# Four fewer steps between query blocks and key blocks in a two-layer Mamba/attention/mixture-of-experts kernel

## The chip, the cores and the metric

The kernel runs on one core of one Trainium2 chip, as one program. The metric is the device time in microseconds (us) of one execution, taken as the median of several runs.

## What is computed

Two layers on 2 x 1024 tokens of 128 numbers. The first has a clipped state-space scan in both directions and a mixture of 8 experts; the second, in which the change lies, has attention with 16 heads of 8 dimensions and a mixture of 64 experts with 8 chosen per token. Cut to the second layer, each with its input `x` already normalised:

```python
q, k, v = split_heads(x @ Wq + bq), split_heads(x @ Wk + bk), split_heads(x @ Wv + bv)
energy = einsum('bhqd,bhkd->bhqk', q, k) + bias_table[clip(i - j + N - 1)]
att = softmax(energy / (sqrt(C) * temp))
attention = (att @ v) @ Wp + bp
rw = top-8 routing weights per token over 64 experts
routed = sum_e rw[t, e] * ((silu(x @ Wg[e].T) * (x @ Wu[e].T)) @ Wd[e].T)
out = x0 + attention + routed + shared_expert(x)
```

## The kernel before

The instruction streams of the five engines are written out by hand, each in its own function, and they meet only by semaphores. The second layer's attention and its experts run interleaved in one loop over steps, which every engine's function walks through in the same way (`for step in range(STEPS)`, L498 for SyncE's queue, L793 for ScalarE, L1178 for TensorE, L1623 for VectorE).

Attention is done twice over. A **query block** (one step: a head, one of 8 query tiles, one half of the keys, both batches) is two matmuls of `query_scores` (L1050) into two of three PSUM banks, and two reductions of `largest` (L1538) on VectorE, which find each query's maximum. There are 16 steps to a head and `BLOCKS` = 256 in all. When a head's 16 steps are through, its maxima are joined (`both_halves`, L1546), turned by TensorE (`maxima_turned`, L1108), split into three bf16 parts (`maxima_parts`, L1551), written by SyncE's queue to the DRAM tensor `d_nm` (`maxima_rows`, L486) and read back from there as three extra rows of the query matrix `Qs` (`maxima_stacked`, L491). In the program's names both `Qs` and `Ks` are parts of `arena`. A **key block** then computes the scores again, with the keys on the partitions and the maximum subtracted by those extra rows: `key_scores` (L1073) on TensorE into two banks, `exponentials` (L751) on ScalarE, and `with_v` (L1097) on TensorE, which gathers products and sums in bank 4. After a head's 16 key blocks VectorE copies bank 4 (`products_copied`, L1565), TensorE turns it (`products_turned`, L1114) and VectorE divides (`divide`, L1570). The biased corner of a block is added from a table `corner_p` in six small matmuls (L1069 in a query block, L1094 in a key block); its slices for the heads to come are fetched by DMAs of ScalarE's queue (`load_corner`, L391), one for the queries' side at `step % 16 == 4` and one for the keys' side after a head's last key block.

Key block number `step - LAG` belongs to step `step`. The first key block of head n, block 16n, is sent to TensorE at the end of step 16n + LAG - 1 (outside of the experts' part, through `while sent <= min(block + 2, BLOCKS - 1)`), and waits for the read-back of the maxima:

```python
if i == 0:
    pe.wait_ge(nm_in[n % 2], 32 * (n // 2 + 1))
```

The maxima of head n are parted on VectorE in step 16n + 18, and SyncE's queue issues the write there and the read-back at step 16n + 19.

From step `PAIRS_FROM` = 100 to `PAIRS_TO` = 196 each step also carries one pair of routed experts' tiles (`pair`, L1169, and `rows_turned`, `gate_up_pair`, `down_pair` below it; `hidden_pair` on VectorE; `rows_back`, `gate_tanh`, `products_out` on ScalarE). GpSimd stores their results to `d_ys` (L610). When all 96 pairs are stored and the weights are ready, GpSimd gathers the experts' rows back, one indirect DMA for each of 16 token tiles and 8 choices, 128 in all (`gather`, L590 to L594); ScalarE scales them (`scaled`, L780, its instruction on L786) and VectorE sums them (`routed`, L1604). How many of these have been put into the loop by a step is told by `routed_step` (L120); it counts in steps and doesn't contain `LAG`. What isn't done by the loop's end follows the last key block, after the final projection. A gather for tile t waits until tile t - 6 was summed (six buffers).

The two helpers `alone` (L92) and `two_buffers` (L87) tell by the step whether a key block runs outside the experts' part, and then with two pairs of banks.

Of the kernel before, what the change touches and what calls it, by code (L numbers as in the profile page):

```python
# [67 lines left out]
PAIRS = MT // 2  # L68
YBUFS = 6
SQUARED = 10  # L70
LAG = 28
BLOCKS = HEADS * QT * 2
STEPS = BLOCKS + LAG
PAIRS_FROM, PAIR_STEPS = 100, 96
# [12 lines left out]
def two_buffers(block):  # L87

    return not PAIRS_FROM <= block + LAG < PAIRS_TO + 2


def alone(block):  # L92

    first = block - block % 2 + LAG
    return first >= PAIRS_TO + 2 or LAG <= first < PAIRS_FROM - 3

# [6 lines left out]
def numbered_units():  # L103

    units = {}
    for step in range(STEPS + 6):
# [3 lines left out]
        if step % 16 == 2 and 0 < step // 16 <= HEADS:  # L110
            units["maxima", step // 16 - 1] = len(units)
        if (step - LAG) % 16 == 4 and step - LAG > 16:
            units["products", (step - LAG) // 16 - 1] = len(units)
    return units
# [1613 lines left out]
```

## Time and profile before

| | us |
|---|---|
| median of the runs | 1134.95 |
| lowest and highest of the three runs | 1125.5, 1136.37 |
| the profiled execution, its own time | 1137.7 |
| span of the profiled execution | 1135.9 |
| TensorE busy | 939.8 |
| VectorE busy | 914.2 |
| ScalarE busy | 748.7 |
| GpSimd busy | 474.4 |

The span runs from the first to the last instruction that the profiler saw; the execution's own time holds 1.8 us around it. Times in the rows are counted from the start of the span. The attention loop begins at about 485 us; step 100 at about 654 us; step 196 at about 960 us.

### The profile page before, as it was taken

The page shows a single profiled execution, that of the slowest core. Times are in us where ns is not written, and L with a number is a line of the kernel's source. Part 1 is how long each engine was busy: PE and PEld are TensorE (multiplying, and loading weights), DVE is VectorE, ACT ScalarE, POOL GpSimd, SP SyncE. Part 2 cuts the span into 40 slices and gives each one's busy share as a digit, 9 for nine tenths or more (in the row PEclk, how much of TensorE's full clock was granted, in tenths as well). Part 3 has the DMA queues.
Part 4 walks back from the last instruction along what each step waited for, and adds up shares of the span by engine and source line. Part 5 has one row for each costly group of instructions (what it writes and reads, how often), then busy time and mean ns, then how long its engine had stood idle before and what let it go on. Part 6 is the DMA issues. An engine that isn't in the chain of part 4 may idle for free.

```text
span 1135.9 us, 19053 instructions
## 1 busy us (share of the span) xinstructions
PE 939.8 (83%) x5806; PEld 575.0 (51%) x5806; DVE 914.2 (80%) x1954; ACT 748.7 (66%) x1495; POOL 474.4 (42%) x506
## 2 busy tenths in 40 slices
PE   4743499999999889886888899999999999887770
PEld 2421388888888775542222256666665655222130
DVE  6799959999999956767999868777877877998623
ACT  5797478888888325310776666666666766877982
POOL 0159900000000501277776534444343432777775
PEclk9767689999999997896899999999999999998995
DMA  8800022211221210461585356676677665242322
GB/s 289 322 24 7 8 66 59 72 56 57 62 67 22 56 30 38 128 137 52 79 154 134 72 144 195 177 198 201 196 187 189 192 172 122 70 66 59 60 66 62
DMA packets 95021, 123.49 MB, mean 109 GB/s; under 512 B 17427, under 2 KB 69611, under 8 KB 94891
## 3 DMA queue, kind: packets, MB, share of 16 engines
q1 hardware_dynamic: 65421, 72.49, 22.4%
q0 software_dynamic: 18432, 44.07, 12.5%
q10 hardware_dynamic: 11070, 5.73, 6.2%
q8 instruction: 48, 0.79, 0.3%
q14 instruction: 50, 0.41, 0.1%
HBM read 79.49 MB, written 43.13 MB: 108 GB/s over the span
## 4 chain that ended last, share of the span: by engine, by line
PE 47%; DVE 18%; POOL 9%; issue 6%; ACT 6%; DMA 3%; ACTq 0%; POOLq 0%; SPq 0%
POOL arena L594 9%; DVE arena L1311 8%; PE psum L1154 7%; PE psum L1105 7%; PE psum L915 6%; PE psum L1165 5%; PE psum L1061 4%; DVE nmh L1544 4%; ACT arena L655 4%; DVE arena L1314 3%; PE psum L1086 3%; PE psum L1143 3%; PE psum L980 2%; DMA d_x<-xsT,slots 2%; PE psum L1069 1%
## 5 line engine op out<-in xcount | busy, mean ns | idle before, releaser
L1544 DVE TENSOR_REDUCE nmh<-psum 128x1 f32<-128x512 f32 x512 | 328.8, 685 | 70.8 <-PE psum L1061 57.7
L655 ACT ACTIVATE arena<-arena,ABC 128x256 f32<-128x256 f32 x608 | 254.5, 496 | 50.2 <-PE psum L915 27.7
L915 PE MATMUL psum<-arena 128*128 128x256 f32 x1024 | 232.9, 387 | 15.7 <-DVE arena L1314 9.0
L1311 DVE SCALAR_TENSOR_TENSOR arena<-arena,decay 128x512 f32<-128x512 f32 x302 | 211.8, 740 | 16.4 <-ACT arena L655 16.0
L915 PEld LDWEIGHTS psum<-arena 128*128 128x128 f32 x1024 | 196.7, 195 | 45.2 <-DVE arena L1314 13.4
L583 POOL DMA_INDIRECT d_xs<-xsT,slots x128 | 125.3, 979 | 81.1 <-issue 42.9
L594 POOL DMA_INDIRECT arena<-d_ys,slots x128 | 125.9, 983 | 41.1 <-issue 38.4
L1061 PE MATMUL psum<-arena 51*128 51x512 bf16 x512 | 103.7, 398 | 34.5 <-DVE nmh L1544 32.0
L610 POOL DMA_DIRECT2D d_ys<-xsT x96 | 69.3, 722 | 142.4 <-ACT xsT L778 136.1
L1314 DVE TENSOR_SCALAR arena<-arena 128x512 f32<-128x512 f32 x304 | 114.5, 416 | 0.0
L567 POOL DMA_INDIRECT xnT<-d_y,slots x16 | 17.5, 1096 | 230.1 <-issue 230.1
L1086 PE MATMUL psum<-arena 51*128 51x512 bf16 x512 | 94.3, 391 | 11.7 <-ACT p_more L757 6.2
L1061 PEld LDWEIGHTS psum<-arena 51*128 51x128 bf16 x512 | 27.6, 94 | 129.9 <-DVE nmh L1544 119.3
L757 ACT ACTIVATE arena<-psum,small 128x1024 f32<-128x1024 f32 x64 | 71.3, 1115 | 28.5 <-PE psum L1086 19.8
L757 ACT ACTIVATE silu_g<-psum,small 128x1024 f32<-128x1024 f32 x64 | 71.4, 1115 | 27.9 <-PE psum L1086 15.5
L757 ACT ACTIVATE up<-psum,small 128x1024 f32<-128x1024 f32 x64 | 71.2, 1113 | 22.6 <-PE psum L1086 22.6
L757 ACT ACTIVATE p_more<-psum,small 128x1024 f32<-128x1024 f32 x64 | 71.2, 1112 | 22.1 <-PE psum L1086 22.1
L600 POOL DMA_DIRECT2D arena<-d_xs x96 | 53.3, 556 | 53.8 <-PE psum L1143 51.3
L1105 PE MATMUL psum<-silu_g,V 128*9 128x512 f32 x256 | 68.9, 617 | 6.9 <-DVE w_gu L1568 6.9
L562 POOL DMA_INDIRECT d_x<-xsT,slots x16 | 66.7, 4168 | 8.1 <-issue 4.6
L1086 PEld LDWEIGHTS psum<-arena 51*128 51x128 bf16 x512 | 24.1, 94 | 89.9 <-issue 47.7
L1105 PE MATMUL psum<-up,V 128*9 128x512 f32 x256 | 68.9, 618 | 0.0
(257 smaller groups left out, 1545.8 us busy)
## 6 DMA issues: line engine op xcount, KB each, us to landing
arena<-in_w SPq DMA_DIRECT2D x192, 152.0 KB, 3.3
d_xs<-zeros SPq DMA_DIRECT2D x50, 256.0 KB, 2.1
arena<-d_xs POOLq DMA_DIRECT2D x96, 128.0 KB, 3.4
d_ys<-xsT POOLq DMA_DIRECT2D x96, 128.0 KB, 3.2
corner_p<-d_runs ACTq DMA_DIRECT2D x27, 192.0 KB, 6.9
w_gu<-in_w_gu SPq DMA_DIRECT2D x13, 256.0 KB, 2.6
up<-in_w_gu SPq DMA_DIRECT2D x12, 256.0 KB, 2.7
d_parts<-arena SPq DMA_DIRECT2D x6, 512.0 KB, 2.7
```

The source lines that it names most:

```text
L583: pool.indirect_dma_start(d_xs, bass.IndirectOffsetOnAxis(ap=slots[:, t, k:k + 1], axis=0), xn1[:, t, :], None).then_inc(scattered, 16)
L594: pool.indirect_dma_start(ybuf[t % YBUFS][k], None, d_ys, bass.IndirectOffsetOnAxis(ap=slots[:, t, k:k + 1], axis=0)).then_inc(y_in[t % YB ...
L655: last = sc.activation(of_state(w, c), both_ways(w, h), ACT.Copy, scale=ABC[:, 1, c:c + 1])
L757: sc.activation(Pt[block % 4], psum[:, first:first + 1024].rearrange("p (a n) -> p a n", a=2), ACT.Exp, scale=inv).then_inc(p_ready, 1)
L915: last = pe.matmul(bank[5 + v % 2][:, 2 * h * P:2 * (h + 1) * P], diagC[:, c, :], of_state(w, c), start=(c == 0), stop=(c == CH - 1))
L1061: last[b] = pe.matmul(out[b], Qs[rows, n * LEN + q * P:n * LEN + q * P + P], Ks[rows, n * LEN + a * 512:n * LEN + a * 512 + 512], start=Tr ...
L1086: last = pe.matmul(bank[first + b], Ks[rows, n * LEN + kt * P:n * LEN + kt * P + P], Qs[rows, n * LEN + h * 512:n * LEN + h * 512 + 512], ...
L1105: last = pe.matmul(bank[4][r:r + HD + 1, :], V[:, b * QT + kt, n, :], Pt[block % 4][:, b, :], start=(kt == 0), stop=(kt == QT - 1))
L1154: last = pe.matmul(bank[6][0:I1, m * PW + a * P:m * PW + (a + 1) * P], m_w[:, p % WBUFS, a, m * I1:(m + 1) * I1], m_xT[p % 2][:, a * P:(a ...
L1311: dve.scalar_tensor_tensor(cur, prev, decay[:, 0:1], cur, ALU.mult, ALU.add).then_inc(step, 1)
L1314: dve.tensor_scalar(cur, cur, -H_MAX, H_MAX, ALU.max, ALU.min).then_inc(step, 1)
L1544: dve.tensor_reduce(nmh[:, n % 2, b * QT + q, a:a + 1], bank[(2, 3, 5)[u % 3]].rearrange("p (a n) -> p a n", a=1), X, ALU.max, negate=True ...
```

## The change

One number: `LAG` goes from 28 to 24. Every key block, and all that is tied to it (exponentials, products, the copying and dividing of a head's products, the keys' side of the corner loads), moves four steps ahead of where it stood against the query blocks. The loop has 280 steps in place of 284. The experts' pairs, the queries' corner loads, the maxima and their way through DRAM, and `routed_step` are tied to the step itself and stay where they were.

```diff
--- before.py
+++ after.py
@@ -68,7 +68,7 @@
 PAIRS = MT // 2
 YBUFS = 6
 SQUARED = 10
-LAG = 28
+LAG = 24
 BLOCKS = HEADS * QT * 2
 STEPS = BLOCKS + LAG
 PAIRS_FROM, PAIR_STEPS = 100, 96
```

On TensorE at the start of the attention loop, from the turning of head 0's maxima (L1112, step 18) on: L1061 is a query block's matmul, L1069 its corner, L1086 a key block's matmul, L1105 the product with V. Before:

```order
L1112 MATMUL psum<-ident,nmc 16x128
L1061 MATMUL psum<-arena 128x512 x2
L1069 MATMUL psum<-corner_p,flipped 128x128 x6
L1061 MATMUL psum<-arena 128x512 x14
L1086 MATMUL psum<-arena 128x512 x4
L1061 MATMUL psum<-arena 128x512 x6
L1086 MATMUL psum<-arena 128x512 x4
```

After:

```order
L1112 MATMUL psum<-ident,nmc 16x128
L1061 MATMUL psum<-arena 128x512 x2
L1069 MATMUL psum<-corner_p,flipped 128x128 x6
L1061 MATMUL psum<-arena 128x512 x6
L1086 MATMUL psum<-arena 128x512 x4
L1061 MATMUL psum<-arena 128x512 x6
L1086 MATMUL psum<-arena 128x512 x4
```

Between the maxima's turning and the first key block stand now the query blocks of steps 19 to 22 in place of 19 to 26 (8 matmuls in place of 16).

On VectorE, from the last part of head 1's maxima (L1563, step 34) on: L1544 is the maximum of a query block, L1568 `products_copied`, L1575 and L1578 `divide`, L1549 `both_halves` of the next head. Before:

```order
L1563 TENSOR_TENSOR nmT<-nmr,nmT 16x128
L1544 TENSOR_REDUCE nmh<-psum 128x1 x22
L1568 COPY w_gu<-psum 128x512
L1544 TENSOR_REDUCE nmh<-psum 128x1 x4
L1549 TENSOR_TENSOR nmc<-nmh 128x16
L1544 TENSOR_REDUCE nmh<-psum 128x1 x2
L1575 RECIPROCAL rec<-psum 128x16
L1578 TENSOR_TENSOR xnT<-psum,rec 128x16x8
```

After:

```order
L1563 TENSOR_TENSOR nmT<-nmr,nmT 16x128
L1544 TENSOR_REDUCE nmh<-psum 128x1 x14
L1568 COPY w_gu<-psum 128x512
L1544 TENSOR_REDUCE nmh<-psum 128x1 x6
L1575 RECIPROCAL rec<-psum 128x16
L1578 TENSOR_TENSOR xnT<-psum,rec 128x16x8
L1544 TENSOR_REDUCE nmh<-psum 128x1 x6
L1549 TENSOR_TENSOR nmc<-nmh 128x16
```

The copy of head 0's products follows 7 steps after the maxima's parting in place of 11, and the division stands ahead of the joining of the next head's maxima, not in the same step with it.

On ScalarE, from the exponentials of key blocks 8 and 9 on: L757 is an exponential, each of one key block, and L392 the load of the queries' corner at step 36. Before:

```order
L757 ACTIVATE silu_g<-psum,small 128x1024
L757 ACTIVATE up<-psum,small 128x1024
L392 DMA corner_p<-d_runs 128x3x256
L757 ACTIVATE arena<-psum,small 128x1024
L757 ACTIVATE p_more<-psum,small 128x1024
```

After:

```order
L757 ACTIVATE silu_g<-psum,small 128x1024
L757 ACTIVATE up<-psum,small 128x1024
L757 ACTIVATE arena<-psum,small 128x1024
L757 ACTIVATE p_more<-psum,small 128x1024
L757 ACTIVATE silu_g<-psum,small 128x1024
L757 ACTIVATE up<-psum,small 128x1024
L392 DMA corner_p<-d_runs 128x3x256
L757 ACTIVATE arena<-psum,small 128x1024
```

The queries' corner load of step 36 now stands behind four more exponentials, since step 36 is that of key block 12 in place of 8. SyncE's and GpSimd's instructions stand as they stood.

## Rows read from the trace of the kernel before

**Rows 1.** The chain of waits, its end (start us, us, what):

```profile
962.69 1.04 POOL arena L594
...
1126.33 2.50 DMA arena<-d_ys,slots
1129.55 1.76 ACT arena L786 x6
```

**Rows 2.** L594, the gathers: instruction, and what GpSimd waited for ahead of them:

```profile
L594 POOL DMA_INDIRECT arena<-d_ys,slots x128: 948/952/1472, 962.7 to 1126.3; - x128
...
  issue: 38.4, 126
...
  DVE resid L1614: 0.3, 1
```

**Rows 3.** Windows: us and count of busy PE, PEld, DVE, ACT, POOL; clock, DMA share, GB/s:

```profile
529.60:542.10 12.50, 6.05 (x23) 1.34 (x22) 11.12 (x18) 1.77 (x2) 9.56 (x10) 0.50 0.18 54
542.10:548.80 6.70, 5.40 (x26) 1.01 (x26) 5.20 (x9) 4.40 (x5) 5.07 (x6) 0.59 0.16 49
547.70:571.50 23.80, 20.81 (x159) 5.56 (x155) 22.32 (x39) 17.13 (x17) 18.02 (x20) 1.00 0.72 102
692.00:742.00 50.00, 49.21 (x379) 30.40 (x378) 39.57 (x76) 34.38 (x64) 20.42 (x32) 1.00 0.69 191
1001.60:1005.00 3.40, 3.38 (x16) 1.13 (x12) 2.73 (x7) 1.99 (x3) 2.55 (x3) 0.50 0.24 59
```

**Rows 4.** Timeline of VectorE (start us, us, what, idle before it):

```profile
538.36 1.29 DVE L1544 TENSOR_REDUCE nmh<-psum 128x1 f32<-128x512 f32 x2 [0.17 <-PE psum L1061]
...
554.56 8.96 DVE L1544 TENSOR_REDUCE nmh<-psum 128x1 f32<-128x512 f32 x14
```

**Rows 5.** Timeline of TensorE, query blocks of steps 38, 39, 55, 71 and 87:

```profile
557.94 0.39 PE L1061 MATMUL psum<-arena 51*128 51x512 bf16 x2 [0.44 <-DVE nmh L1544]
...
559.24 0.39 PE L1061 MATMUL psum<-arena 51*128 51x512 bf16 x2
...
583.04 0.39 PE L1061 MATMUL psum<-arena 51*128 51x512 bf16 x2
...
606.82 0.39 PE L1061 MATMUL psum<-arena 51*128 51x512 bf16 x2
...
630.60 0.39 PE L1061 MATMUL psum<-arena 51*128 51x512 bf16 x2
```

**Rows 6.** Timeline of SyncE's queue, heads 1 to 4: reads of d_nm, and one write:

```profile
556.16 0.59 SPq L495 DMA_DIRECT2D arena<-d_nm  x2
...
581.95 0.56 SPq L495 DMA_DIRECT2D arena<-d_nm  x2
...
603.62 0.56 SPq L495 DMA_DIRECT2D arena<-d_nm  x2
...
626.02 0.34 SPq L489 DMA_DIRECT2D d_nm<-nmT  x1
627.48 0.59 SPq L495 DMA_DIRECT2D arena<-d_nm  x2
```

**Rows 7.** Timeline of ScalarE's queue, the queries' corner load at step 84:

```profile
626.49 0.37 ACTq L392 DMA_DIRECT2D corner_p<-d_runs  x1
```

**Rows 8.** DMA queues in 627.48:631.5 us (packets, MB, share of 16 engines):

```profile
q10 hardware_dynamic: 329, 0.17, 53.4%
```

**Rows 9.** The same, queue q1 in 560.1:560.9, 584.4:585.2, 607.8:609.2, 631.5:632.2:

```profile
q1 hardware_dynamic: 98, 0.10, 41.1%
...
q1 hardware_dynamic: 92, 0.09, 41.3%
...
q1 hardware_dynamic: 142, 0.11, 31.5%
...
q1 hardware_dynamic: 54, 0.01, 8.2%
```

**Rows 10.** The same, queue q1 in 1067.1:1068.7, where head 15's rows are read:

```profile
q1 hardware_dynamic: 54, 0.01, 3.5%
```

## The prediction

> **What bounds the kernel now.** I read the chain of waits first, from its end. The last thing in it is the return of the routed experts' rows: from 962.69 us on it follows GpSimd's gathers, then the landing of the last one and ScalarE's scaling of it [rows 1]. The gathers' own line says how tightly: 128 of them start between 962.7 and 1126.3 us, 1.28 us apart, and all that GpSimd waited for VectorE's freeing of a buffer in that stretch is 0.3 us [rows 2]. So from step 196, where the last pair is stored, to the end the time is 128 gathers and their landing, about 173 us, whatever the attention does beside them, as long as it ends earlier. The closing stretch of key blocks, which the change shortens, runs beside the gathers.
>
> What sets the end is thus the moment at which the loop reaches step 196. Of the way there I read windows. In the experts' part (steps 100 to 196) TensorE is busy 49.21 of 50 us at full clock [rows 3]; its work there stays the same, 96 pairs, 96 query blocks and 96 key blocks. Between about step 32 and step 100 VectorE is the bound: 22.32 of 23.8 us busy for a head's 16 steps, TensorE 20.81 [rows 3]. Before the first key block VectorE and TensorE hand each other banks at half clock (0.50): 1.45 us per step, with VectorE idle 0.17 us at each [rows 3, 4].
>
> So the question is only what happens to steps 20 to 100.
>
> **The change part by part.** *(a) Four steps change their kind.* Steps 24 to 27 get key blocks. What they cost is known from the steps in which key blocks begin now: steps 28 to 31 take the 6.7 us from 542.1 to 548.8, most of it at half clock [rows 3]. After the change steps 24 to 27 take these 6.7 us (in place of 4 x 1.45 = 5.8), and steps 28 to 31 run as later ones do, at full clock with VectorE without a pause, 4 reductions of 0.64 us (8.96 / 14) for two steps [rows 4], that is 5.1 us in place of 6.7. The sum is 6.7 + 5.1 - 5.8 - 6.7 = -0.7 us. A step with both blocks is no dearer than a step with a query block alone, since VectorE sets the pace of both. The bounds are -1.6 (the clock comes up sooner) and +3 (it comes up one stretch of 3.4 us later).
>
> *(b) The first key block of a head comes four steps nearer to the read-back of its maxima.* This is the wait that the change can lay open. The read-back is issued at step 16n + 19, the key block that needs it will be asked for at the end of step 16n + 23 in place of 16n + 27. For heads 1 to 4, which start before step 100, the reads are issued at 556.16, 581.95, 603.62 and 627.48 us [rows 6]. Undisturbed such a read is quick: that of head 15 is issued and its 54 packets all come within 1.6 us [rows 10]. But in these heads it isn't undisturbed. ScalarE's queue issues the queries' corner load 1 us ahead of it (626.49 against 627.48 us) [rows 6, 7], and for the next 4 us the hardware queues show only q10, 329 packets of that load, and none of q1, SyncE's own [rows 8]; the read's 54 packets stand in the 0.7 us after that [rows 9]. It is the same in each of the four heads: the packets come up to 560.9, 585.2, 609.2 and 632.2 us [rows 9], 3.3 to 5.6 us after the issue. At present nobody notices, since the key block is due 4 steps later, at some 565, 589, 613 and 637 us (6 us, 4 steps of 23.8 / 16, after the times below).
>
> TensorE has the query block of step 16n + 23 behind it at 559.24, 583.04, 606.82 and 630.60 us, plus 0.39 each [rows 5]. It would then stand until the packets are in: 1.3, 1.8, 2.0 and 1.2 us, 6.3 together. Behind the waiting key block TensorE has the next query blocks in its order, so VectorE, the bound here, runs dry after what lies in the three banks. TensorE's own slack against VectorE, 0.44 us at every second step [rows 5], takes some of it off; the way from the last packet to the semaphore, and the fact that the corner load now stands behind the exponential of a block with a corner of its own, put about as much on again. I take 6.2 us. The bounds are 0 (the read slips ahead of the corner load) and 6.3 + 4 x 0.9 = 9.9 (the corner load starts 0.5 us later, 0.4 us for the semaphore, no slack). In the experts' part the steps are twice as long ((960 - 654) / 96 = 3.2 us) and the wait isn't reached: 4 steps are 12.6 us there. For head 0 no corner load of ScalarE stands ahead of the read (the first is that of step 36), so I count no wait. Heads 12 to 15 begin beside the gathers, where a wait of the same size costs nothing.
>
> A rule of the Trainium skill speaks against this stall. "DMA: Bandwidth & Descriptors", section "Queues, rings and completion order", says that each DMA engine goes round the queue rows that have work, a packet at a time, so a small read on one queue would not stand behind a large load on another. By it the read would land about 1.6 us after its issue, before TensorE asks. The trace disagrees, with 329 packets of q10 against none of q1 in 4 us [rows 8]; wherever the read is held, it is held until the corner load is nearly through.
>
> *(c) Work that spreads out.* A head's product copy and division come four steps earlier on VectorE, away from the joining and parting of the next maxima, and the six small matmuls of the keys' corner come right behind those of the queries. VectorE idles 1.5 us in a head's 16 steps [rows 3]; a part of that, 0.35 us a head, may go. For four heads -1.4 us, with bounds of 0 and -4.
>
> *(d) The clock.* A pause of 2 us in TensorE's work, next to the small ones, can drop it to half clock: at 1001.6 us it stands at 0.50 for 3.4 us, after several waits of 0.3 to 0.8 us for VectorE, and is then busy all of it [rows 3]. A step at full clock holds 20.81 / 16 = 1.3 us of TensorE's work [rows 3], so 3.4 us at half clock put it 1.7 us behind, less 0.4 of slack: 1.3 us for each drop. With four stalls I expect one or two drops, +2.0 us; bounds 0 and 5.2.
>
> *(e) The end.* Four key blocks fewer after step 256 let the attention end some 5 us (4 x 1.3) earlier. Its place is beside the gathers, so this is worth nothing. The scalings and sums left over for after the loop rise from 37 to 40 on ScalarE; there too the last gather comes later than they do.
>
> Sum: -0.7 + 6.2 - 1.4 + 2.0 = +6.1 us at step 100, carried unchanged through the experts' part and the gathers. The profiled execution takes 1137.7 us by its own time (span 1135.9); it would take 1143.8. The median of the runs is 1134.95, 2.75 lower, so I forecast 1134.95 + 6.1 = 1141 us, 0.5% slower. A measurement of this kernel tells about 1% (11.3 us) from no change, so the forecast lies inside what counts as the same.
>
> **The rivals.** *No stall.* The read gets ahead of the corner load, which the change puts up to half a microsecond later on ScalarE, or the two queues share after all as the quoted rule has it. Then (b) and (d) fall away and -0.7 - 1.4 = -2.1 us remain: 1133 us. Not slower. For it speaks only that half microsecond against a lead of 1.0 us; against it, that the same order shows in all four heads.
>
> *The clock falls in each stall, and the corner load moves with the key blocks.* Then (b) is 9.9 and (d) 5.2: -0.7 + 9.9 - 1.4 + 5.2 = +13 us, 1148 us. It decides if each stall is over 2 us and TensorE stays at half clock after it, as it did for 3.4 us at 1001.6.
>
> *The closing stretch does count.* If ScalarE's exponentials and scalings in the tail held up the gathers through the six buffers, four key blocks fewer would bring up to 4 x 1.3 us, with (a) and (c) some 7 us: 1128 us. Against it stands the 0.3 us that GpSimd waited for a freed buffer [rows 2].
>
> **How the numbers follow.** The forecast (+3 to +9 us, 1138 to 1144) gets 0.52, no stall 0.22, the greater stall with the clock 0.18, the closing stretch 0.08. The range for 8 in 10 leaves out half of the last and some of the third, and must hold the scatter of the runs, which for the kernel before went from 1125.5 to 1136.37: 1130 to 1149. Faster by over 1% (under 1123.6) needs the last case and more: 0.03. Slower by over 1% (over 1146.3) is most of the third case and a little of the first: 0.15. The rest, 0.82, is within 1%.
>
> **What would show it.** In the trace after, the gathers' first start should lie about 6 us later than 962.7 and their last start the same amount later than 1126.3. In heads 1 to 4 TensorE should have an idle time of 1 to 2 us before the first key-block matmul at step 16n + 23, ended by a DMA or by nothing the profile can name, and VectorE one as long in the next step. The granted clock should show 0.50 once or twice between 550 and 650 us. The attention's last product should lie about as late as now, or a microsecond later, not 5 us earlier. The prediction is wrong if a head's 16 steps before step 100 still take 23.8 us or less, if the experts' part takes more than 1 us more or less than now, or if GpSimd waits between gathers.

## The result

The changed kernel takes 1143.70 us (median of 20 runs, 1133.71 to 1148.79) against 1134.37 us for the kernel before (20 runs, 1121.8 to 1136.4): 0.94% slower by the ratio of the runs, 1.0094 with a 95% interval of 1.0064 to 1.0124. The forecast was 1141 us, 0.5% slower, in a range of 1130 to 1149. The way and the cause were right. The size was two thirds of what the medians moved by and well under half of what the loop had lost by step 100 (6.1 against 15.0 us), and three of the four terms of the sum were off, one of them in its sign.

The times of either kernel fall into two groups some 11 us apart (before: 1122 to 1126 and 1133 to 1136; after: 1134 to 1139 and 1143 to 1149). As far as one profile of the lower group shows, the difference arises before the attention loop; see the last section. So what follows compares stretches of the loop.

**The profile after.** TensorE's timeline, the first key block of heads 1 to 4, with the idle time before it in brackets:

```profile
556.12 0.39 PE L1061 MATMUL psum<-arena 51*128 51x512 bf16 x2
560.01 1.04 PE L1086 MATMUL psum<-arena 51*128 51x512 bf16 x4 [3.50 <-DMA arena<-d_nm]
...
590.91 0.61 PE L1086 MATMUL psum<-arena 51*128 51x512 bf16 x2 [4.57 <-DMA arena<-d_nm]
...
619.02 0.61 PE L1086 MATMUL psum<-arena 51*128 51x512 bf16 x4 [1.82 <-DMA arena<-d_nm]
...
644.14 0.61 PE L1086 MATMUL psum<-arena 51*128 51x512 bf16 x4 [1.59 <-DMA arena<-d_nm]
```

These are the waits that [rows 5] didn't yet have: TensorE is through with the query block of step 39 and stands until the maxima of head 1 are back. Together 11.5 us. The list of waits for TensorE sums all of them, those of heads 12, 13 and 15 too (us in total, times, longest):

```profile
PE psum L1086 <- DMA arena<-d_nm: 14.5, 7, 4.6
```

The queues at the same place, to be read beside [rows 6, 7]. SyncE's timeline:

```profile
551.21 0.32 SPq L489 DMA_DIRECT2D d_nm<-nmT  x1
552.64 0.58 SPq L495 DMA_DIRECT2D arena<-d_nm  x2
553.26 5.11 SPq L380 DMA_DIRECT2D arena<-d_parts  x8
```

ScalarE's queue:

```profile
552.23 0.39 ACTq L392 DMA_DIRECT2D corner_p<-d_runs  x1
```

The DMA queues in the 4.6 us after the read's issue (552.64 to 557.2), to be read beside [rows 8]: nothing of q1.

```profile
q10 hardware_dynamic: 275, 0.14, 78.5%
q0 software_dynamic: 32, 0.07, 4.7%
```

The corner load is only 0.41 us ahead of the read now (0.99 us in head 4 before), and the read is held all the same. And the clock: two stretches after the two longest waits, and the experts' part, which answers to [rows 3]; columns as there, the granted clock is the third number from the end.

```profile
559.30:569.50 10.20, 8.86 (x38) 1.44 (x38) 5.49 (x9) 4.92 (x5) 7.76 (x9) 0.50 1.07 173
590.00:600.20 10.20, 8.68 (x38) 1.45 (x38) 5.30 (x9) 4.73 (x5) 7.76 (x9) 0.50 0.87 188
692.00:742.00 50.00, 49.25 (x381) 30.55 (x381) 39.65 (x76) 34.43 (x64) 20.41 (x32) 1.00 0.70 192
```

TensorE is at half clock for 10.2 us after each of the two, busy nearly all of it, and VectorE, busy 22.32 of 23.8 us before, has 5.49 us of work in 10.2. The gathers, beside [rows 2]:

```profile
L594 POOL DMA_INDIRECT arena<-d_ys,slots x128: 947/952/1284, 974.3 to 1135.1; - x128
...
  DVE resid L1614: 0.3, 1
```

They start 11.6 us later than before and still run without a pause.

**Where the time went.** VectorE's first reduction of step 0 and of step 100 give the length of the first hundred steps. Before:

```profile
485.80 1.29 DVE L1544 TENSOR_REDUCE nmh<-psum 128x1 f32<-128x512 f32 x2 [0.66 <-PE psum L1061]
...
654.78 1.29 DVE L1544 TENSOR_REDUCE nmh<-psum 128x1 f32<-128x512 f32 x2 [2.73 <-PE psum L1061]
```

After:

```profile
483.53 0.69 DVE L1544 TENSOR_REDUCE nmh<-psum 128x1 f32<-128x512 f32 x1 [0.66 <-PE psum L1061]
...
667.51 0.69 DVE L1544 TENSOR_REDUCE nmh<-psum 128x1 f32<-128x512 f32 x1 [2.33 <-PE psum L1061]
```

169.0 us before, 184.0 after: +15.0. The same reading of VectorE's timeline at other steps, for this kernel and those of the experiments (us; each stretch from the first reduction of one step to that of the other):

| steps | before | after | corner_step5_24 | busy_24 | stack_wait_24 |
|---|---|---|---|---|---|
| 20 to 32 | 18.3 | 17.4 | 17.2 | 18.2 | 18.1 |
| 39 to 40 (head 1's wait) | 1.25 | 4.94 | 1.25 | 4.34 | 2.62 |
| 40 to 48 | 11.6 | 14.2 | 12.1 | 12.1 | 12.1 |
| 48 to 64 (head 2) | 23.8 | 30.9 | 24.0 | 29.4 | 30.1 |
| 64 to 80 (head 3) | 23.8 | 25.3 | 24.0 | 27.2 | 25.2 |
| 80 to 96 (head 4) | 23.8 | 25.1 | 24.0 | 24.8 | 26.2 |
| 104 to 184 | 252.4 | 251.8 | 251.4 | 251.4 | 251.8 |
| 184 to 196 | 37.0 | 36.2 | 36.2 | 36.2 | 36.2 |

For the profiled pair the whole account is: +15.0 to step 100, -1.1 to step 196, -2.8 for the gathers (from first to last start 160.8 us against 163.6; the other runs spread from 161.0 to 162.8 with either lag, so most of this is probably chance), and -2.3 ahead of the loop: +8.8, the difference of the spans (1144.7 and 1135.9).

### The profile page after: what moved, and what is told of

The parts are those of the page before. It is cut to its first block, busy times and chain, and to the rows that moved or that the text cites. A ratio compares the mean times of both kernels' runs of the same rounds, so it can differ in the third digit from the quotient of the medians.

```text
span 1144.7 us, 19050 instructions
## 1 busy us (share of the span) xinstructions
PE 941.2 (82%) x5806; PEld 573.2 (50%) x5806; DVE 914.5 (80%) x1954; ACT 748.3 (65%) x1495; POOL 470.7 (41%) x506
## 4 chain that ended last, share of the span: by engine, by line
PE 47%; DVE 21%; ACT 7%; DMA 6%; issue 6%; POOL 1%; SPq 0%; ACTq 0%; POOLq 0%
DVE arena L1311 7%; PE psum L1105 7%; PE psum L1154 7%; PE psum L915 6%; DVE nmh L1544 6%; PE psum L1165 5%; PE psum L1061 5%; ACT arena L655 4%; PE psum L1086 4%; DVE arena L1314 3%; PE psum L1143 3%; DMA arena<-d_nm 3%; PE psum L980 2%; DMA d_x<-xsT,slots 2%; POOL arena L594 1%
## 5 line engine op out<-in xcount | busy, mean ns | idle before, releaser
L1544 DVE TENSOR_REDUCE nmh<-psum 128x1 f32<-128x512 f32 x512 | 329.5, 685 | 82.1 <-PE psum L1061 69.7
L594 POOL DMA_INDIRECT arena<-d_ys,slots x128 | 123.0, 961 | 41.1 <-issue 38.4
L1061 PE MATMUL psum<-arena 51*128 51x512 bf16 x512 | 104.4, 401 | 28.1 <-DVE nmh L1544 26.1
L1086 PE MATMUL psum<-arena 51*128 51x512 bf16 x512 | 96.0, 403 | 23.7 <-DMA arena<-d_nm 14.5
L757 ACT ACTIVATE silu_g<-psum,small 128x1024 f32<-128x1024 f32 x64 | 71.4, 1115 | 46.5 <-PE psum L1086 29.8
L1061 PEld LDWEIGHTS psum<-arena 51*128 51x128 bf16 x512 | 27.9, 95 | 128.2 <-DVE nmh L1544 117.2
L757 ACT ACTIVATE arena<-psum,small 128x1024 f32<-128x1024 f32 x64 | 71.4, 1116 | 31.4 <-PE psum L1086 21.8
L757 ACT ACTIVATE up<-psum,small 128x1024 f32<-128x1024 f32 x64 | 71.2, 1112 | 22.6 <-PE psum L1086 22.6
L757 ACT ACTIVATE p_more<-psum,small 128x1024 f32<-128x1024 f32 x64 | 71.2, 1113 | 22.1 <-PE psum L1086 22.1
L1086 PEld LDWEIGHTS psum<-arena 51*128 51x128 bf16 x512 | 24.8, 95 | 99.4 <-issue 62.2
L1105 PE MATMUL psum<-silu_g,V 128*9 128x512 f32 x256 | 69.0, 619 | 6.4 <-DVE w_gu L1568 6.4
L562 POOL DMA_INDIRECT d_x<-xsT,slots x16 | 66.2, 4135 | 8.1 <-issue 4.6
L1105 PE MATMUL psum<-up,V 128*9 128x512 f32 x256 | 69.0, 619 | 0.0
```

The source lines that it names most:

```text
L594: pool.indirect_dma_start(ybuf[t % YBUFS][k], None, d_ys, bass.IndirectOffsetOnAxis(ap=slots[:, t, k:k + 1], axis=0)).then_inc(y_in[t % YB ...
L757: sc.activation(Pt[block % 4], psum[:, first:first + 1024].rearrange("p (a n) -> p a n", a=2), ACT.Exp, scale=inv).then_inc(p_ready, 1)
L1061: last[b] = pe.matmul(out[b], Qs[rows, n * LEN + q * P:n * LEN + q * P + P], Ks[rows, n * LEN + a * 512:n * LEN + a * 512 + 512], start=Tr ...
L1086: last = pe.matmul(bank[first + b], Ks[rows, n * LEN + kt * P:n * LEN + kt * P + P], Qs[rows, n * LEN + h * 512:n * LEN + h * 512 + 512], ...
L1105: last = pe.matmul(bank[4][r:r + HD + 1, :], V[:, b * QT + kt, n, :], Pt[block % 4][:, b, :], start=(kt == 0), stop=(kt == QT - 1))
L1544: dve.tensor_reduce(nmh[:, n % 2, b * QT + q, a:a + 1], bank[(2, 3, 5)[u % 3]].rearrange("p (a n) -> p a n", a=1), X, ALU.max, negate=True ...
```

## The experiments

All kernels stand against runs of the kernel before on the same chip. The first five ask whether the loss is the held read and nothing else.

**corner_early_24**: LAG 24, the queries' corner load 8 steps earlier.

```diff
-                if step % 16 == 4 and 0 < step // 16 - 1 < HEADS - 2:
-                    sc.wait_ge(unit_psum, UNIT["scores", step - 17, 1] + 1)
-                    load_corner(sc, 0, step // 16 + 1)
+                if step % 16 == 12 and 0 < step // 16 < HEADS - 2:
+                    sc.wait_ge(unit_psum, UNIT["scores", step - 9, 1] + 1)
+                    load_corner(sc, 0, step // 16 + 2)
```

> LAG 24 as in the changed kernel, with the queries' corner load of ScalarE's queue issued 8 steps earlier (step % 16 == 12), so that it is through before the maxima are read back at step 16n + 19. If the wait of TensorE for the read (3.5, 4.6, 1.8 and 1.6 us ahead of key blocks 16, 32, 48 and 64) comes from the corner load standing ahead of it: no such wait over 0.3 us in these heads, no half clock between 550 and 650 us, steps 0 to 100 in about 168 us in place of 184, and a time of the kernel before minus 0 to 3 us (ratio 0.997 to 1.0). If the read is slow because it comes too late in any case, or GpSimd's scatters slow it: waits of over 1 us remain and the ratio is 1.005 to 1.01.

Measured: 0.9978 (0.9947 to 1.0009). No wait for the read in any head, the clock full from 530 us up to 1035 us, and 169.0 us to step 100. The whole loss is gone with LAG still at 24.

**corner_early_28**, the same edit in the kernel before.

> The control: the kernel before (LAG 28) with the same corner load 8 steps earlier. The read has 4 steps more there, so no theory expects a change: ratio 0.998 to 1.002. If the corner load costs something beside the read's wait (it takes DMA time from the scatters, say), this would be faster than before by some us.

Measured: 0.9967 (0.9926 to 1.0008), 169.2 us to step 100. No change that can be told. So the early load is worth nothing by itself; it pays only where the read is late.

**corner_on_sync_24**: the load at its old step, on SyncE's queue behind the read, and no longer on ScalarE's (the three lines are taken out there).

```diff
+                if step % 16 == 4 and 0 < step // 16 - 1 < HEADS - 2:
+                    sp.wait_ge(unit_psum, UNIT["scores", step - 17, 1] + 1)
+                    load_corner(sp, 0, step // 16 + 1)
                 if step in (37, 53):
```

> LAG 24, the queries' corner load at its old step but on SyncE's queue, where it stands behind the read of the maxima. The same bytes move at the same time, only the order against the read differs. If it is the order of the two hardware queues: the read lands within 2 us of its issue, no wait of TensorE, ratio 0.997 to 1.0. If it is the load's share of the DMA engines: the read still takes 4 us or more and the ratio stays at 1.005 to 1.01.

Measured: 1.0017 (0.9983 to 1.0052), 170.2 us to step 100. The same bytes right behind the read no longer hold it: no wait in heads 1 and 4. In heads 2 and 3 1.6 and 1.0 us are left, though. SyncE's timeline tells why:

```profile
574.96 0.32 SPq L489 DMA_DIRECT2D d_nm<-nmT  x1
579.94 0.56 SPq L495 DMA_DIRECT2D arena<-d_nm  x2
...
600.09 0.32 SPq L489 DMA_DIRECT2D d_nm<-nmT  x1
604.35 0.56 SPq L495 DMA_DIRECT2D arena<-d_nm  x2
```

It is the write ahead of the read that takes 5.0 and 4.3 us there in place of 1.4; the read is issued that much later. Packets of the loads issued before it on the same queue (2048 bytes each, the stacked rows of heads 8 to 15) were still moving then. That they are the reason wasn't tested here; stack_wait_24 below shows the same.

**lag_26**: `LAG = 26`, nothing else.

> LAG 26: the first key block of a head is asked for two steps (3 us) later than with 24. By the wait theory the waits of 3.5 and 4.6 us shrink to about 0.5 and 1.6 us and those of 1.8 and 1.6 us vanish, the clock falls once at most, and the time is 0 to 3 us above before (ratio 1.0 to 1.003). If the loss came from the number of key blocks in the closing stretch or from the new places of copying and dividing, half of it would stay: ratio 1.004 to 1.005.

Measured: 0.9985 (0.9949 to 1.0021), 169.3 us to step 100. One wait of 0.7 us and one of 0.1 us are left, the clock never falls between 541 and 647 us. Two steps more are enough. Half of the loss should have stayed if it were tied to the number of key blocks in the closing stretch, and nothing that can be told does.

**corner_step5_24**: LAG 24, the load one step later, by `step % 16 == 5` and `step - 18` in place of 4 and 17. This is the sharpest test of the order: the load is issued 1.3 to 2.1 us behind the read, and the same bytes move.

> LAG 24 with the queries' corner load on ScalarE's queue again, one step later (step % 16 == 5), so that it is issued 1 to 2 us behind the read of the maxima in place of 0.4 us ahead. If only the order at the issue decides: the read's packets are in within 1.7 us of its issue, no wait of TensorE for it over 0.5 us in heads 1 to 4, steps 0 to 100 in about 169 us (184 with LAG 24 as it is), ratio 0.997 to 1.0. If the load slows the read whenever they overlap: waits of 1 us and more stay, ratio 1.003 or more.

Measured: 0.9978 (0.9941 to 1.0016), 168.5 us to step 100, no wait in heads 1 to 4. SyncE's queue:

```profile
554.20 0.58 SPq L495 DMA_DIRECT2D arena<-d_nm  x2
```

and ScalarE's, 2.1 us behind it:

```profile
556.28 0.43 ACTq L392 DMA_DIRECT2D corner_p<-d_runs  x1
```

The DMA queues from the read's issue for 1.7 us (554.2 to 555.9), where in the changed kernel q1 had nothing in 4.6:

```profile
q0 software_dynamic: 32, 0.07, 12.7%
q1 hardware_dynamic: 59, 0.02, 7.6%
```

The load pays for it in its turn. Issued behind SyncE's stacked rows, it has one packet moved in its first 3.5 us (556.28 to 559.8); only later do the two queues move packets side by side (562 to 564 us):

```profile
q1 hardware_dynamic: 278, 0.51, 85.8%
q10 hardware_dynamic: 1, 0.00, 0.1%
...
q1 hardware_dynamic: 94, 0.16, 64.8%
q10 hardware_dynamic: 164, 0.08, 34.7%
```

TensorE goes from the query block of step 39 into head 1's first key block with no idle time between:

```profile
557.68 0.39 PE L1061 MATMUL psum<-arena 51*128 51x512 bf16 x2
557.91 0.38 PE L1086 MATMUL psum<-arena 51*128 51x512 bf16 x2
```

The next three ask why the loss was larger than the packets' times foretold.

**busy_24**: LAG 24 with 14 extra matmuls in the waits of heads 1 and 2. Their products land in a free bank and are overwritten.

```diff
+                if n in (1, 2) and i == 0:
+                    for _ in range(14):
+                        pe.matmul(bank[first], Ks[0:MAXROW, (n - 1) * LEN:(n - 1) * LEN + P], Qs[0:MAXROW, (n - 1) * LEN:(n - 1) * LEN + 512], start=True, stop=True)
                 if i == 0:
                     pe.wait_ge(nm_in[n % 2], 32 * (n // 2 + 1))
```

> LAG 24 with the wait left as it is, but TensorE given 14 extra matmuls (some 3 us, into a free bank, overwritten after; their results are not used) ahead of the first key block of heads 1 and 2, the two after which the clock fell to half for 10.2 us. If the half clock is a part of the loss by itself: the clock stays full there, and steps 0 to 100 take 184 - 2 x 2.4 = about 179 us. If the wait alone is the loss: 184 us as before, or more by what the extra matmuls overrun the wait.

Measured: 1.0068 (1.0031 to 1.0105), 182.1 us to step 100, where about 179 was expected if the half clock counts. TensorE's timeline in head 1 (L1081 is the extra work, L1089 the key block in this kernel's numbers):

```profile
556.65 0.39 PE L1061 MATMUL psum<-arena 51*128 51x512 bf16 x2
556.88 3.18 PE L1081 MATMUL psum<-arena 48*128 48x512 bf16 x14
560.56 0.61 PE L1089 MATMUL psum<-arena 51*128 51x512 bf16 x4 [0.49 <-DMA arena<-d_nm]
```

There the step is still 3.1 us too long (4.34 against 1.25), but the clock stays full after it, and steps 40 to 48 take 12.1 us as without a wait; in the changed kernel they took 14.2 at half clock. So the half clock costs 2.2 us of its own. In head 2 the wait went on for 1.0 us beyond the extra work and the clock fell for 6.8 us; in head 3 it fell where it hadn't in the changed kernel. The cost is shown for one head, not for four.

**stack_later_24**: the stacked rows of heads 8 to 15 at steps 41 and 57 in place of 37 and 53.

> LAG 24 with SyncE's loads of the stacked rows of heads 8 to 15 at steps 41 and 57 in place of 37 and 53, where they follow the read of heads 1 and 2 at once. In those two heads 1.7 and 2.4 us pass from the read's last packet to TensorE's start, 0.7 in heads 3 and 4. If those loads hold up the read's completion: the waits of 3.5 and 4.6 us fall by 1 to 1.8 us each to 2.5 and 3, and steps 0 to 100 take 2 to 4 us less than 184. If not, they stay.

Measured: 1.0075 (1.0032 to 1.0118), 182.9 us. This one tested nothing. SyncE's queue waits for nothing between the two places, so it issued the loads just as early:

```profile
551.68 0.58 SPq L495 DMA_DIRECT2D arena<-d_nm  x2
552.31 4.84 SPq L380 DMA_DIRECT2D arena<-d_parts  x8
```

It does show how far things differ in what is in effect the changed kernel: the waits are 3.2, 3.4, 2.4 and 1.6 us, and half clock follows each of them, for 10.2 us after the first and for 3.4 us after each of the others.

**stack_wait_24**: the same with a wait that holds the loads back.

```diff
-                if step in (37, 53):
-                    stack_rows(sp, 2, (37, 53).index(step))
+                if step in (43, 59):
+                    sp.wait_ge(unit_psum, UNIT["scores", step - 1, 1] + 1)
+                    stack_rows(sp, 2, (43, 59).index(step))
```

> The test that stack_later_24 failed to be: there SyncE's queue, which waits for nothing in between, issued the stacked rows right behind the read all the same (0.6 us after it). Here it first waits for the query blocks of steps 42 and 58, so that these loads start 5 us later. If they hold up the read's completion: in heads 1 and 2 TensorE starts 0.7 us after the read's last packet, not 1.3 to 2.4, the waits are 1.5 to 2.5 us in place of 3.2 to 4.6, the clock falls less, and steps 0 to 100 take 177 to 180 us in place of 182.9 to 184. If not, waits and time stay as they were.

Measured: 1.0104 (1.0036 to 1.0173) from 4 runs, 179.4 us to step 100. All four times (1140.9 to 1143.3) look like those of an upper group, so this ratio can't be set beside the others; the stretches can. SyncE's queue:

```profile
551.05 0.32 SPq L489 DMA_DIRECT2D d_nm<-nmT  x1
552.63 0.58 SPq L495 DMA_DIRECT2D arena<-d_nm  x2
561.60 3.77 SPq L380 DMA_DIRECT2D arena<-d_parts  x8
576.39 0.32 SPq L489 DMA_DIRECT2D d_nm<-nmT  x1
583.57 0.56 SPq L495 DMA_DIRECT2D arena<-d_nm  x2
```

In head 1 the wait is 1.8 us in place of 3.2 to 3.5: with nothing of SyncE's queue right behind the read, TensorE starts 0.6 us after its last packet and not 1.7, and the clock stays full. In head 2 it is 3.8 us, for another reason: the delayed loads are still running, and the write of the maxima takes 7.2 us (576.39 to 583.57). So the stacked rows do hold up what stands beside them on SyncE's queue, and moving them only moves the harm.

The last two ask what sets the end, and what a better kernel would do.

**pairs96_24**: corner_early_24 with `PAIRS_FROM, PAIR_STEPS = 96, 96`.

> LAG 24 with the early corner load (corner_early_24), and the experts' part from step 96 to 192 in place of 100 to 196. If the time of the last pair plus 128 gathers sets the end: the first gather comes 4 steps of 1.5 us earlier, less what TensorE then waits for the first rows of the experts, so 3 to 6 us less: ratio 0.993 to 0.996 against before. If the attention's end sets it, or the experts' rows aren't there yet: ratio 0.998 as with corner_early_24.

Measured: 0.9906 (0.9870 to 0.9943), median 1124.38 us. The gathers start between 951.8 and 1113.0 us. This is more than the 3 to 6 us that were expected. The four steps taken off, 96 to 100, had lasted 9.1 us in corner_early_24 and 11.0 in the kernel before, not 4 x 1.5. The experts' rows have just become the limit, 0.58 us of wait at the first pair:

```profile
646.04 0.44 PE L1143 MATMUL psum<-ident,arena 128*128 128x128 f32 x2 [0.58 <-DMA arena<-d_xs]
```

**pairs96_28**: the kernel before with the same one line.

> The kernel before (LAG 28, corner load untouched) with the experts' part from step 96. If the last pair and the gathers set the end and the closing stretch is worth nothing: the same gain as with LAG 24 and the early corner load, less the 1 us that the experts' part is longer at LAG 28, ratio 0.991 to 0.994. If four key blocks more in the closing stretch count now that the gathers end earlier: ratio 0.995 or more, and in the trace GpSimd waits for a freed buffer or ScalarE's last scalings come after the last landing.

Measured: 0.9923 (0.9882 to 0.9964), median 1124.85 us. The gathers start between 951.8 and 1113.9 us; GpSimd waits 0.9 us in all for freed buffers. Its attention ends later, as the last product of key block 255 shows, first this kernel:

```profile
1089.72 1.03 PE L1105 MATMUL psum<-p_more,V 128*9 128x512 f32 x4 [0.55 <-ACT p_more L757]
```

then pairs96_24:

```profile
1084.80 1.03 PE L1105 MATMUL psum<-p_more,V 128*9 128x512 f32 x4
```

4.9 us apart, with the same first gather and spans of 1123.5 and 1122.6 us.

## Why the prediction was right, and where it wasn't

**What bounds the kernel: right.** The end hangs on step 196 and 128 gathers. The changed kernel's gathers start 11.6 us later and wait for VectorE as little as before; an experts' part that starts four steps earlier brings 8.7 to 9.6 us with either lag, and four key blocks fewer in the closing stretch bring nothing that can be told (pairs96_24 against pairs96_28). The third rival, that this stretch counts, is out. The attention's last product comes 4.8 us later (1102.8 against 1098.0 us by its end), where the prediction had it at most 1 us later; the loop is 11.6 us late by then, and the closing stretch takes 6.8 of it back, which brings nothing at the end.

**(a) Four steps change their kind: about right.** -0.7 us was forecast for steps 20 to 32; the runs at LAG 24 in which I read it gave -0.1 to -1.1.

**(b) The wait for the maxima: the right place, mis-sized.** The cause is shown: the loss goes when the corner load is 8 steps earlier, and just as well when it is 2 us later, behind the read; with LAG 28 the same edit does nothing. The term was 6.2 us, the waits are 11.5. The trace after splits them (us; idle from the end of the last query block, the read's last packet of data, the key block's start):

| head | idle from | last packet | key block | to the packet | from it |
|---|---|---|---|---|---|
| 1 | 556.51 | 558.32 | 560.01 | 1.8 | 1.7 |
| 2 | 586.34 | 588.44 | 590.91 | 2.1 | 2.5 |
| 3 | 617.20 | 618.33 | 619.02 | 1.1 | 0.7 |
| 4 | 642.55 | 643.44 | 644.14 | 0.9 | 0.7 |

The part up to the last packet is 5.9 us, where 6.3 was forecast: right in sum. In head 1 the corner load was issued 0.41 us ahead of the read in place of 1.02 and the packets came later, in heads 3 and 4 it was the other way round. The part that was mis-sized is the completion, from the last packet to TensorE's start: 5.6 us. The prediction set it against TensorE's slack and put both together at about nothing, with 0.4 us a head in its upper bound. Of the slack, 0.4 us was there in heads 3 and 4, where the stretches grew by 1.4 and 1.2 us for waits of 1.8 and 1.6. The long completions of heads 1 and 2 are those of a held read with SyncE's next loads, the stacked rows, right behind it: 1.2 to 2.5 us in the changed kernel, lag_26, busy_24 and stack_later_24. With these loads held back it is 0.6 us (head 1 of stack_wait_24). It is 0.6 us too in head 2 of corner_on_sync_24, where the loads stand behind the read but the read isn't held. The upper bound of 9.9 was too low for the same reason, since no row of before showed a completion with such loads behind it.

The prediction also read the same lead of 1 us into all four heads of before. In head 2 the load was issued 3.0 us ahead of the read (578.92 against 581.95 us), since the write took 3.5 us there.

On completions the Trainium skill says, in "DMA: Bandwidth & Descriptors", section "Queues, rings and completion order", that a semaphore's increment lands only after every earlier write of its DMA engine. The loads here were issued behind the read, so whether this rule makes the lag is open; head 1 of stack_wait_24 shows the lag go with them (0.6 us for 1.7).

By the same section's rule on going round the queues, which the prediction weighed, the read would have shared the engines with the load. At the start of a transfer the traces disagree: with the load 0.41 us ahead q1 moved nothing for 4.6 us, with the load 2.1 us behind the read's packets were all in within 1.7 us. Later on they agree: in corner_step5_24 the queues moved 94 and 164 packets side by side in 2 us. This speaks for a hold ahead of the engines' queues and not in them, but no experiment here shows where it is.

**(c) Work that spreads out: the wrong sign.** I had 0.35 us a head saved. Without a wait steps 32 to 96 take 95.9 us at LAG 24 (corner_step5_24) against 94.5 before: 1.4 us more, not less. Which of the moved instructions costs it wasn't tried. From step 100 to 196, where I expected no change, the changed kernel takes 304.5 us against 305.6: 0.6 us less in steps 104 to 184, 0.8 less in 184 to 196, 0.3 more in the first four. These 1.1 us are over the 1 us that the prediction had named as a sign of being wrong; their cause wasn't looked into.

**(d) The clock: right in kind, short in length.** Two drops came between 550 and 650 us, as forecast, but of 10.2 us each, not 3.4. The first cost 2.2 us beyond its wait (busy_24), where 1.3 was forecast. For the second 2.3 us are left of head 2's 6.9 after its wait of 4.6; no run shows this one by itself.

**The sum.** At step 100 it was +6.1, it is +15.0: (b) and (d) together 8.2 forecast, and 15.3 by the stretches of the table (summed before rounding; 39 to 40: 3.7; 40 to 48: 2.2 against corner_step5_24, which has no wait; heads 2, 3 and 4: 6.9, 1.4, 1.2 against the same run). The second rival, a greater stall with the clock at +13 us, describes the profiled pair better than the forecast does; its condition (over 2 us each, half clock after) was met in two of the four heads. The median moved by 9.3 us, less than either group of times did: before, 7 runs have a mean of 1123.8 and 13 of 1135.2; after, 9 have 1135.6 and 11 have 1146.4. So each group moved by 11.2 to 11.8 us, near twice the forecast, and 9 runs fell into the lower group instead of 7, by chance as far as these numbers tell.

## What to carry to other kernels

Before a consumer is moved nearer to a small DMA, look up in the trace when the packets really come, not when the DMA is issued, and which large transfer stands in front of it on any hardware queue. Swapping the order of the two by a microsecond or two can be worth more than several steps of distance. And a lag can be shortened without gain: ask which engine the end waits for (here GpSimd's gathers, so the start of the experts' part is what moves it: 0.8 to 0.9%).

## What wasn't expected of the hardware

A small transfer on one hardware queue (54 packets) behind a large one on the other (400 packets of 512 bytes and less) waited until the large one was nearly through: in heads 1 to 4 of both kernels its first packet came 4.4 to 5.5 us after the large one's issue, where alone it comes 0.9 us after its own. Issued 1.3 to 2.1 us behind the small one, the large one cost it nothing in heads 1 to 3 and 0.5 us in head 4 (last packet 2.0 us after the issue in place of 1.5).

In the changed kernel TensorE's waits of 3.5 and 4.6 us were followed by 10.2 us at half clock (1.2 GHz), though it was busy 8.9 and 8.7 us of them, and those of 1.6 and 1.8 us weren't. The length of the wait alone doesn't tell: in stack_later_24 a wait of 3.4 us was followed by 3.4 us at half clock and so was one of 1.6, and in busy_24 6.8 us followed a wait of 1.0.

The part ahead of the attention loop varies by some 11 us from run to run whatever the kernel: the loop begins at 471.2 us in the profile of corner_early_24, whose run (1120.89 us) is the only profiled one of a lower group, and at 481.8 to 485.4 in the others. The traces show where they part. It is in GpSimd's 16 scatters of the first layer's rows (L562), from which TensorE's next operands are read back. Their last in corner_early_24, then in the kernel before, and what TensorE waited there in the latter:

```profile
114.97 8.88 POOL L562 DMA_INDIRECT d_x<-xsT,slots  x1 [0.30 <-issue]
...
123.94 16.26 POOL L562 DMA_INDIRECT d_x<-xsT,slots  x1 [0.30 <-issue]
...
PE psum L884 <- DMA xsT<-d_x: 10.7, 1, 10.7
```

All the other profiles have the scatter of 16.3 us and the wait. Why a scatter takes so long in some runs is open, and so is whether every time of a lower group comes about in this way.
